# An attention and expert layer: the prologue moved into the first max pass, and attention results sent through memory and divided per batch

### What does this kernel compute?

```python
b, t, c = x.shape                       # 4, 1024, 128;  H = 16, HD = 8
xn = _layernorm(x, axis=-1)
# attention on xn
q, k, v = (proj(Wq, bq), proj(Wk, bk), proj(Wv, bv))
attn = jnp.einsum('bhqd,bhkd->bhqk', q, k) * scale + alibi
attn = jnp.where(causal, attn, jnp.finfo(x.dtype).min)
p = jax.nn.softmax(attn, axis=-1)
out = jnp.einsum('bhqk,bhkd->bhqd', p, v).transpose(0, 2, 1, 3).reshape(b, t, c)
out = out @ Wo + bo
# experts on xn: 8 experts, the best 2 of each token, hidden size 512
logits = flat_x @ Wr
top_vals, top_idx = jax.lax.top_k(logits, TOP_K)
g = jnp.einsum('nc,ech->neh', flat_x, Wg); u = jnp.einsum('nc,ech->neh', flat_x, Wu)
eo = jnp.einsum('neh,ehc->nec', jax.nn.silu(g) * u, Wd) * DEPTH_SCALE
# result: x + attention + sum of the two chosen experts' eo, weighted
```

### What does the change do?

Only batches 0 and 1 are normalised and projected ahead of the first max pass, with batch 0 in halves; the transposes, logits and projections of batches 2 and 3 stand as 18 pieces between the chunks of that pass, and their splits go to GpSimd during groups 0 to 3. The norm takes its moments from one instruction per token tile. The choice of experts is spread over groups 0 to 3 on VectorE, and the scatters start in group 5, from the token rows themselves. The two halves of each group's result are stored to memory as they are; once the four groups of a batch are there, one load brings them back with channels on partitions, the denominators are inverted, stored and spread by a load, and one multiplication divides the batch. Six of the eight output projections stand in the last group, two in the seventh expert tile. The biases of the values are added where the values are copied per group. In the diff, added functions that aren't shown (`store_split`, `split_first`, `take_later`) do for a half or a batch what the kernel before did in its prologue loops; `invert` is a wait for the denominators and a reciprocal of them.

```diff
...
-LATE_MAXIMA, EARLY_MAXIMA, LAST_RESULT, FIRST_RESULT = 1, 18, 9, 23
+LATE_MAXIMA, EARLY_MAXIMA = 1, 18
+
+
+
+PROJECTED_AT = (6, 11, 16, 21, 26, 31)
+PEELED = 7
+RECIPROCAL_IN, MULTIPLY_IN, PROJECT_IN = 1, 4, 6
+
+
+
+LATE_PIECES = (0, 1, 4, 5, 6, 8, 9, 12, 13, 16, 17, 20, 21, 22, 24, 25, 28, 29)
+
+
+
+COUNT_GROUP, COUNT_AT = 2, 4
+SCATTER_FROM = 5
+SCATTERS_AFTER = {3: 4, 8: 1, UNITS - 1: 1}
+MORE_SCATTERS_TO = SCATTER_FROM + 4
+PADS_IN = {0: range(0, 3), 1: range(3, 6), 3: range(6, 9)}
+assert PAD_LOADS == 9
+LATER_SPLITS = {2: 2, 4: 3}
...
-            if i == LAST_RESULT and g:
-                turns.append(("result", g - 1, 1))
-            if i == FIRST_RESULT:
-                turns.append(("result", g, 0))
-    return turns + [("result", G - 1, 1)]
+            if not ahead and i in PROJECTED_AT:
+                turns.append(("wo", g, i))
+    return turns
 
...
+            def place_results(g, hf):
+
+                sp.wait_ge(s_ocopy, g * 2 + hf + 1)
+                sp.dma_start(results[g, :, :, hf * HALF:(hf + 1) * HALF].rearrange("h w t -> (h w) t"),
+                             ot[hf][:, :]).then_inc(s_taken[hf], 16)
+
+            def gather_results(b):
+
+                for hf in range(2):
+                    sp.wait_ge(s_taken[hf], (b + 1) * NHG * TAKEN)
+                mine = results[b * NHG:(b + 1) * NHG].rearrange("g h w t -> (g h) w t")
+                if b:
+                    sp.wait_ge(s_stored, 16 * b)
+                sp.dma_start(den[:, :], mine[:, HD, :].rearrange("m (c t) -> m c t", t=P)).then_inc(s_den[b], 16)
+                sp.dma_start(attn[:, b * T:(b + 1) * T], mine[:, 0:HD, :]).then_inc(s_num[b], 16)
+
+            def store_reciprocals(b):
+
+                sp.wait_ge(s_recip, b + 1)
+                sp.dma_start(den_rows[b].rearrange("h (c t) -> (h c) t", t=P), den[:, :]).then_inc(s_stored, 16)
+
+            def spread_reciprocals(b):
+
+                sp.wait_ge(s_stored, 16 * (b + 1))
+                if b:
+                    sp.wait_ge(s_attn, b)
+                sp.dma_start(den_all, den_rows[b].unsqueeze(1).to_broadcast([H, HD, T])).then_inc(s_spread, 16)
 
             def expert_weights(e):
...
             for g in range(G):
                 place_maxima(g, 1)
+                if g:
+                    place_results(g - 1, 1)
+                if g == 0:
+                    sp.wait_ge(s_pad, 2)
+                for i in PADS_IN.get(g, ()):
+                    sp.dma_start(slots[i * PAD * P:(i + 1) * PAD * P, :].rearrange("(j p) c -> p j c", p=P),
+                                 padrow[:, :, :]).then_inc(s_padded, 16)
+                if g in LATER_SPLITS:
+                    store_later_split(LATER_SPLITS[g])
+                if g == WEIGHTS_FROM:
+                    sp.wait_ge(s_v_ps, 2 * B)
+                    for b in range(2, B):
+                        sp.wait_ge(s_split[b], STORED)
+                if WEIGHTS_FROM <= g < WEIGHTS_FROM + E:
+                    expert_weights(g - WEIGHTS_FROM)
                 if g + 1 < G:
                     place_maxima(g + 1, 0)
-                if g == 0:
-                    sp.wait_ge(s_v_ps, B)
-                if 1 <= g <= E:
-                    expert_weights(g - 1)
+                done = g // NHG - 1
+                if g % NHG == 0 and g:
+                    gather_results(done)
+                place_results(g, 0)
+                if g % NHG == 1 and g > NHG:
+                    store_reciprocals(done)
+                if g == G - 2:
+                    sp.wait_ge(s_vcopy, G)
+                    for b in range(B):
+                        sp.dma_start(xres[:, b * T:(b + 1) * T].rearrange("p (f m) -> p f m", f=2),
+                                     x[b].rearrange("(f p j) c -> p f (j c)", f=2, j=QT)).then_inc(s_xres, 16)
                 if g + 2 < G:
+                    if (g + 2) % NHG == 0:
+                        sp.wait_ge(s_split[(g + 2) // NHG], STORED)
                     sp.wait_ge(s_score, exps_of(g, 7))
                     load(g + 2, 0)
+                    if g % NHG == 1 and g > NHG:
+                        spread_reciprocals(done)
                     sp.wait_ge(s_score, exps_of(g, UNITS - 1))
                     load(g + 2, 1)
...
+            place_results(G - 1, 1)
+            gather_results(B - 1)
+            load_pair(Count(2))
+            store_reciprocals(B - 1)
+            spread_reciprocals(B - 1)
+            load_pair(Count(3))
...
+            def scatter(k):
+
+                r, n = divmod(k, NT)
+                if k == NT:
+                    pool.wait_ge(s_scatter[0], NT * 16)
+                    nc.gpsimd.tensor_copy(xn[:, :, C:ROW], meta[:, :, 1, 0:2]).then_inc(s_second, 1)
+                    pool.wait_ge(s_second, 1)
+                pool.indirect_dma_start(slots[:, :], bass.IndirectOffsetOnAxis(ap=slot_of[:, n, r:r + 1], axis=0),
+                                        xn[:, n, :], None).then_inc(s_scatter[r], 16)
...
+                read_chunk(0, i)
+            join_maxima(0)
+
+            choosing, placing = choose(), place()
+            for g in range(G):
+                ahead = g + 1 < G
+                for i in range(FILLS):
+                    if ahead:
+                        read_chunk(g + 1, i)
+                    if i % 4 == 2:
+                        settled()
+                        next(choosing if g < COUNT_GROUP else placing, None)
+                    if (g, i) == (COUNT_GROUP, COUNT_AT):
+                        take_counts()
+                    if i == 32 and g and g % NHG == 0:
+                        invert(g // NHG - 1)
+                    if i == 4 and g > NHG and g % NHG == 2:
+                        divide(g // NHG - 1)
+                    if not ahead and i < B:
+                        add_bias(i)
+                    if not ahead and i == B:
+                        dve.wait_ge(s_weights, 3 * E * 16)
+                        dve.wait_ge(s_owner, 1)
+                        dve.wait_ge(s_score, exps_of(G - 2, UNITS - 1))
+                        copy_weights(Count(0))
+                        copy_weights(Count(1))
+                        dve.wait_ge(s_xbo, B)
+                    if not ahead and i in PROJECTED_AT:
+                        dve.wait_ge(s_chunk, filled("wo", g, i))
+                        add_residual(PROJECTED_AT.index(i), ps[:, bank_of("wo", g, i), :])
+                if ahead:
+                    join_maxima(g + 1)
+
+            for s in range(2):
...
+                if peeled and s.c == RECIPROCAL_IN:
+                    invert(B - 1)
+                if peeled and s.c == MULTIPLY_IN:
+                    divide(B - 1)
+                if peeled and s.c == PROJECT_IN:
+                    for k in range(2):
+                        dve.wait_ge(s_wo, k + 1)
+                        add_residual(2 * B - 2 + k, ps[:, 4 + k, :])
...
+            pe.wait_ge(s_ident, 16)
+            for i in range(2):
+                transpose_tokens(0, i)
+            pe.wait_ge(s_wqk, 4 * 16)
+            for i in range(2):
+                for s in range(2):
+                    project(0, s, i)
+            pe.wait_ge(s_const, CONST)
+            route(0)
+            for i in range(2):
+                value(0, i)
+            for i in range(2):
+                transpose_tokens(1, i)
+            route(1)
+            for s in range(2):
+                for i in range(2):
+                    project(1, s, i)
+            for i in range(2):
+                value(1, i)
+
+            def later_pieces():
+
+                for b in range(2, B):
                     for i in range(2):
-                        last = nc.tensor.matmul(ps[:, 2 + 2 * s + i, :], w[:, :],
-                                                xt[b % 2][:, i * HALF:(i + 1) * HALF], start=True, stop=True)
-                    last.then_inc(s_qk_ps, 1)
-
-                if b:
-                    pe.wait_ge(s_v, 2 * b)
-                for j in range(BT):
-                    last = nc.tensor.matmul(ps[:, 6 + j // 4, (j % 4) * P:(j % 4 + 1) * P],
-                                            xt[b % 2][:, j * P:(j + 1) * P], wv_sb[:, :], start=True, stop=True)
-                last.then_inc(s_v_ps, 1)
-
-
-            pe.wait_ge(s_mask, 1)
-            pe.wait_ge(s_ones, 1)
...
                                             stop=(kt == (QT - 1 if hf == 0 else BT - 1)))
                 last.then_inc(s_pv, 1)
 
-            def transpose_result(g, hf):
-                pe.wait_ge(s_ocopy, g * 2 + hf + 1)
-                wait_bank(pe, "result", g, hf)
+            def project_heads(n, bank):
+
+                pe.wait_ge(s_attn, n // 2 + 1)
+                heads = attn[:, n * HALF:(n + 1) * HALF].rearrange("c (p j) -> c p j", j=QT)
                 for j in range(QT):
-                    last = nc.tensor.transpose(ps[:, bank_of("result", g, hf), j * P:(j + 1) * P],
```

(118 more changed lines are left out.)

673 lines of the change are left out of this document (362 added, 311 removed).

### What did one profiled run look like?

How to read it: one execution, slowest core, us unless ns; L and a number is a source line. 1 busy time by engine, 2 the same in 40 slices (tenths; PEclk the granted TensorE clock), 3 DMA queues, 4 the chain that set the end, 5 groups by cost and what they waited for, 6 DMA issues and landing times.

```text
span 774.6 us, 17771 instructions
## 1 busy us (share of the span) xinstructions
PE 702.5 (91%) x5610; PEld 434.4 (56%) x5611; DVE 591.3 (76%) x1773; ACT 436.6 (56%) x892; POOL 327.7 (42%) x625
## 2 busy tenths in 40 slices
PE   2973599999999999999999999998899999999980
PEld 2552134444444444444444443543699999999980
DVE  5697999888888988988988898882456666666645
ACT  3542037877777776777777777678543333333330
POOL 2354025543653563464456356447123333333330
PEclk9976559999999999999999999999999999999995
DMA  7779932145224324413211211203122222222218
GB/s 158 167 197 273 195 60 58 41 104 114 66 67 108 85 51 105 108 34 102 74 48 44 69 53 41 65 16 121 18 46 50 51 51 45 50 49 50 51 34 325
DMA packets 114493, 66.74 MB, mean 86 GB/s; under 512 B 65804, under 2 KB 102924, under 8 KB 114428
## 3 DMA queue, kind: packets, MB, share of 16 engines
q1 hardware_dynamic: 99596, 50.12, 27.7%
q10 hardware_dynamic: 10512, 6.89, 4.2%
q0 software_dynamic: 4320, 8.92, 3.5%
HBM read 41.30 MB, written 24.19 MB: 85 GB/s over the span
## 4 chain that ended last, share of the span: by engine, by line
PE 74%; DVE 9%; DMA 6%; issue 3%; ACT 3%; POOL 3%; SPq 1%; POOLq 0%; ACTq 0%; DVEq 0%
PE ps L1230 16%; PE ps L1084 15%; PE ps L1131 15%; PE ps L1113 14%; PE ps L1240 8%; PE ps L1142 2%; DMA ks<-alibi_parts 2%; DMA vall<-routed 2%; DMA qs<-mt 1%; DVE mx L926 1%; POOL prob_sb L599 1%; DVE junk L921 1%; ACT prob_sb L700 1%; PE ps L1049 1%; PE ps L1212 1%
## 5 line engine op out<-in xcount | busy, mean ns | idle before, releaser
L700 ACT ACTIVATE prob_sb<-ps 128x512 f32<-128x512 f32 (+1 forms) x608 | 307.4, 577 | 106.8 <-PE ps L1113 81.4
L921 DVE CUSTOM_DVE_ANT_0 junk<-ps,causal_sb 128x256 bf16<-128x256 f32 (+3 forms) x512 | 218.5, 486 | 40.2 <-PE ps L1084 37.4
L1084 PE MATMUL ps<-ks,qs 99*128 99x512 bf16 (+3 forms) x768 | 233.2, 341 | 9.9 <-DVE mx L921 7.6
L1113 PE MATMUL ps<-qs,ks 127*128 127x128 bf16 (+4 forms) x1152 | 226.0, 275 | 3.7 <-DMA qs<-mt 2.2
L926 DVE TENSOR_REDUCE mx<-ps 128x1 f32<-128x512 f32 x256 | 157.2, 681 | 7.0 <-PE ps L1084 5.7
L599 POOL TENSOR_SCALAR_AFFINE_SELECT prob_sb<-prob_sb 128x512 f32<-128x512 f32 x128 | 79.5, 633 | 188.6 <-ACT prob_sb L700 188.6
L1131 PE MATMUL ps<-prob_sb,vs 128*32 128x512 f32 (+3 forms) x1536 | 156.8, 496 | 0.6 <-POOL prob_sb L599 0.3
L1084 PEld LDWEIGHTS ps<-ks,qs 99*128 99x128 bf16 x768 | 70.8, 99 | 125.9 <-DVE mx L921 37.5
L1113 PEld LDWEIGHTS ps<-qs,ks 102*128 102x128 bf16 (+1 forms) x1152 | 101.6, 98 | 69.7 <-ACT prob_sb L700 10.5
L1230 PE MATMUL ps<-row_t,prob_sb 128*128 128x128 f32 x1136 | 138.4, 275 | 1.1 <-DVE row_t L974 1.1
L1230 PEld LDWEIGHTS ps<-row_t,prob_sb 128*128 128x128 f32 x1136 | 132.5, 192 | 1.3 <-issue 1.3
(11 more groups left out here) (133 smaller groups left out, 499.1 us busy)
## 6 DMA issues: line engine op xcount, KB each, us to landing
qs<-q_split SPq DMA_DIRECT2D x96, 96.0 KB
ks<-k_split SPq DMA_DIRECT2D x96, 96.0 KB
slots<-padrow ACTq DMA_DIRECT2D x9, 520.0 KB, 10.7
row_x<-slots SPq DMA_DIRECT2D x144, 32.0 KB
q_split<-weights SPq DMA_DIRECT2D x10, 256.0 KB, 4.8
q_split<-prob_sb SPq DMA_DIRECT2D x10, 256.0 KB, 4.0
weights<-in_L_attn_x SPq DMA_DIRECT2D x4, 512.0 KB, 5.0
weights<-in_L_ffn_Wg SPq DMA_DIRECT2D x8, 256.0 KB, 2.9
```

What stands on the lines that cost most here:

```text
L700: nc.scalar.activation(prob[u % PROBS][:, h:h + heads, 0:n], ps[:, score_bank(g, j), 0:heads * n].rearrange("p (c t) -> p c t", c=heads), ...
L921: ins = nc.vector.tensor_tensor_reduce(out=junk[bank][:, k * n:(k + 1) * n], in0=src, in1=causal_sb[:, HALF - n:HALF], scale=1.0, scalar=N ...
L1084: last = nc.tensor.matmul(ps[:, bank_of("chunk", g, i), k * n:(k + 1) * n], qs[g % 2][0:ROW_MAX, qt // QT, h + k, (qt % QT) * P:(qt % QT + ...
L1113: last = nc.tensor.matmul(ps[:, score_bank(g, j), k * n + lo - q0:k * n + hi - q0], ks[g % 2][0:rows, kt // QT, h + k, (kt % QT) * P:(kt % ...
```

### How fast was the old version?

| | |
|---|---|
| time, median of 3 | 776.27 us |
| profiled execution, its time / its span | 776.42 us / 774.6 us |
| TensorE busy / VectorE / ScalarE / GpSimd | 91% / 76% / 56% / 42% |
| TensorE busy, 0 to 100 us | 60.0 us |
| TensorE busy, 100 to 300 us / 300 to 535 us | 198.84 us / 231.14 us |
| granted TensorE clock, 66 to 100 us / 300 to 535 us | 0.53 / 1.00 of full speed |
| TensorE busy, 760 to 775 us (the final sum) | 0 us |

### What did the forecast say?

TensorE was taken to bound the kernel from about 110 us until the experts end, VectorE and waits before that. The terms 25 + 14 - 3 + 15 - 5 = 46 us accompanied a forecast of 728 us, range 710 to 744.

### Faster or slower?

New time over old: 0.956, so faster.

The changed kernel took 745.03 us in the median of four executions (738.76 to 753.67) against 775.91 us of the kernel before; the ratio is 0.956, with a 95% interval of 0.951 to 0.961. One execution, at 753.67 us, was disturbed and isn't in the ratio. The ratio is worth 0.044 x 776 = 34 us. The profiled execution took 738.76 us, so its trace shows a little more than that: 774.6 - 737.0 = 37.6 us of span.

A forecast was written before the change was run, and what follows sets the result against it.

The forecast's parts named there:

- prologue: Before group 0 and through its max pass: reads start near 40 us, pass takes 45 us, ending near 85; 25 us gained.
- result transposes: In the main groups, 128 transposes of results go from TensorE's path, 14.7 us of weight loads alone; about 14 us gained.
- choice of experts: Added to VectorE in groups 0 to 3, where 23.5 us a pass leave room; charged 3 us.
- transition: From last products to first expert matmul, 15.5 us: head transposes go, six output projections move into the last group; 15 us gained.
- first expert tiles: Early expert tiles wait for rows or for the last batch's four trips through memory; charged 5 us.
- way to slower: Results' stores delay group g+2's loads in one queue: 14 loads late by 7.41 us lose 104 us, about 834 us; slower 0.03.

### Why the kernel got faster, and by less than forecast

The main cause is the prologue. Before, VectorE could not read the first chunk until all four batches were projected and the experts chosen, at 86.84 us; after, it reads at 40.76 us, and in the profiled execution the first max pass ends at 72.5 us instead of 109.6, which is 37.1 of the 37.6 us gained. With the projections of batches 2 and 3 put back ahead of the first max pass, the kernel took 0.978 of the time before; with the choice of experts put back in one piece around the start of group 0, 0.973; with both, 770.1 us or 0.9903, against 0.956 of the changed kernel. So undoing these two moves takes 26.6 of the 34 us away, some 6 us of it because by the traces group 0 then ended later (142.5 us) than in the kernel before (136.2 us). What is left, 0.0097 x 776 = 7.5 us, is all that the results through memory, the other half of the change, and the quicker norm bring besides: in the profiled execution of the changed kernel the savings and costs behind the prologue cancel.

The prediction was 728 us, with a range of 710 to 744; the measured 745.03 us is one us above it (about 742 us by the ratio of 0.956). Its terms add up to 46 us, which gives 730 us and not 728. Direction and main mechanism were right; the terms of the sum were off in both directions.

- *The prologue was forecast to give 25 us.* The first max pass ended 37.1 us earlier in the profiled execution. The estimated start near 40 us was right (40.76); the pass took 31.7 us and not 45. That execution was a lucky one: of five traced kernels with this same prologue two ended the pass at 72.5 and 73.0 us, and three at 79.1 to 80.1 us, 29.5 to 30.5 us earlier than before. In those three VectorE's norm of the last two batches met GpSimd's splits of batch 1 and took 13.8 us instead of 6.2, so that the reads began at 46.4 to 46.8 us and not near 40. The forecast had no such term.
- *The result transposes were forecast to give about 14 us.* This was sound. Where VectorE has room, groups 5 to 14, ten groups gained 11.4 us, and in a run with eight transposes of a constant put into each group they took 11.1 us of it back (264.2 to 275.3 us).
- *The choice of experts was charged 3 us in groups 0 to 3, since reads of 23.5 us "leave room".* This step failed. A group takes 26.3 us when TensorE sets it, which leaves VectorE under 3 us, and the instructions of the spread work add up to 3.7 to 4.9 us in each of groups 0 to 3 and 2.5 in group 4. Reads and work make 27.2 us in group 1 and 28.3 in group 3, which ran at full clock and took 27.4 and 28.8 us. The five groups became 7.2 us longer, although their transposes had gone too. Some of that is TensorE's clock, 0.89 in group 0 and 0.94 in group 2: in another run, which changes only the projections at the end, group 0 ran at full clock and took 27.3 us instead of 29.8. With the choice of experts done in one piece around the start of group 0, groups 1 to 3 took 26.3 to 26.9 us. Spreading it was still a good bargain: in one piece it cost 13 us more.
- *The transition was forecast to give 15 us; it gave 4.4.* The gap between the last product and the first expert matmul did go as forecast, from 15.5 us to nothing (515.0 and 515.1 us). The step that failed is that the six projections moved into the last group were taken as free there. That group has no chunks, but TensorE still was on its path, and each projection took about 1.84 us (the mean of five in the chain) instead of about 0.95, since its stationary operand takes every fourth token: 329 ns for a weight load that takes 192 ns with adjacent tokens. Six of them are 11 us, and the last group to its last product grew from 23.8 to 34.8 us. In a run whose projections read adjacent tokens instead, a projection took 0.89 to 1.09 us, and the stretch from the last join of maxima to the first expert matmul fell from 34.9 to 29.3 us. The Trainium skill's "SBUF — State Buffer" (section "Door 1: The DMA port swizzle", the note on cachelines) says that SBUF has 16-byte lines and that each access which crosses to a new line pays; a stride of four fp32 values takes one value from each line, and the pair 329 and 192 ns agrees with the note's first half, though no other stride was run that would show the lines as the reason. The same note counts four fp32 as a stride that is still free, which these loads contradict; the measurement decides.
- *The first expert tiles were charged 5 us; they cost 8.1.* In the changed kernel three gaps between tile starts are too long by 2.7, 1.9 and 3.8 us. The first two are expert rows whose loads wait in one queue behind the last batch's trips through memory and VectorE's inversion of its denominators; in a run that issues these rows first the first eight tiles took 26.2 us instead of 29.0, so 2.8 of the 4.6 us went. The third is the last two projections, 3.73 us for both.
- *The way to slower was late loads of the next groups behind the results' stores, 7.41 us in each of 14 groups.* It did not come: in groups 5 to 14 TensorE was busy 263.18 of 264.2 us.

### What carries over to other kernels?

Work that moves off a serial start into a steady loop costs about what exceeds the slack there, and more where it makes TensorE wait long enough for its clock to fall, so take the slack per iteration from the engine that will carry it (here 26.3 - 23.5 us) and compare it with the work per iteration before calling it hidden. When an operand's layout changes so that a transpose can go, look up the access pattern with which the next instruction reads it: here a stride nearly doubled the price of the projection that was to profit. And when several parts of a change act on separate stretches, cut both traces at the same events and sum the stretches; the total alone would have hidden four terms that cancel. Where two executions of the same code differ, compare them instruction by instruction from the start before the clock is blamed: here, by the traces, a lower clock early on went with the faster pass, since it delayed GpSimd until VectorE was almost done.

### What did the runs show of the hardware?

TensorE's clock fell after short waits. In the changed kernel, TensorE waited from 142.87 to 143.96 us for the last reads, and soon after ran at half clock (1.2 instead of 2.4 GHz) for 3.4 us. The window of that stretch, and TensorE's timeline around it, in which a chunk's matmul takes 0.38 us before and 0.61 us after the wait:

```profile
144.40:147.80 3.40, 3.40 (x13) 0.73 (x6) 2.59 (x6) 0.73 (x2) 1.39 (x4) 0.50 0.03 6
```

```profile
142.27 0.38 PE L1356 MATMUL ps<-ks,qs 75*128 75x512 bf16 x1
...
143.96 0.27 PE L1367 MATMUL ps<-ident,mx 128*16 128x128 f32 x1 [1.09 <-DVE mx L1136]
...
145.88 0.61 PE L1356 MATMUL ps<-ks,qs 75*128 75x512 bf16 x1
```

In this trace the clock was 1.00 from 129.7 to 144.4 us, 0.50 for the 3.4 us, and 1.00 again to 159.8 us. The run with eight transposes of a constant in each group gave TensorE more to do, and in its trace the clock was full from 68 us to the end of the experts; whether the transposes did that was not tried apart. The Trainium skill's "TensorE: Matmul & The Clock Gate" (section "A second HAM failure mode: psum-queue depth-cycling") tells of a kernel whose short idles between groups of matmuls made the clock swing between its two levels. This trace agrees on the swing (1.00, 0.50, 1.00 after a wait of 1.09 us); the cycling through PSUM banks that the page has with it is not shown here.

VectorE and GpSimd slowed each other. The first max pass ended at 72.5 us in the changed kernel's trace and at 80.1 us in that of the run which only reorders the loads of expert rows, with the same code up to there. VectorE's norm of the last two batches and GpSimd's first split of batch 1, in the changed kernel:

```profile
32.83 6.17 DVE L977 TENSOR_SCALAR xn_all<-weights,prob_sb 128x128 f32<-128x128 f32 x16
```

```profile
36.78 2.13 POOL L643 TENSOR_TENSOR weights<-weights,attn 128x1024 f32<-128x1024 f32 x1 [7.75 <-ACT attn L794]
```

The same two in the other run:

```profile
33.03 13.84 DVE L976 TENSOR_SCALAR xn_all<-weights,prob_sb 128x128 f32<-128x128 f32 x16
```

```profile
34.20 2.19 POOL L642 TENSOR_TENSOR weights<-weights,attn 128x1024 f32<-128x1024 f32 x1 [4.87 <-ACT attn L793]
```

Of VectorE's 16 operations, those alone took 0.34 us each; those that ran beside one of GpSimd's took about as long as that one did (for example 2.15, 1.18 and 2.28 us beside 2.18, 1.04 and 2.12 us). In the changed kernel GpSimd started so late that only the last operation met it. In the other run seven did, and the first read came at 46.79 us instead of 40.76. Two more of the traced runs with this prologue are like the late one (GpSimd from 33.8 to 33.9 us, norm 13.8 us, pass to 79.1 and 79.2 us), and one lies between (norm from 33.38 us, GpSimd from 36.74 us, so three operations met it; norm 8.9 us, pass to 73.0 us). TensorE's clock was also at the lower level for longer in the pass of the late run than in that of the changed kernel:

```profile
45.40:48.80 3.40, 3.40 (x8) 1.54 (x7) 1.50 (x7) 1.25 (x3) 2.82 (x2) 0.50 1.07 296
```

```profile
39.00:56.10 17.10, 11.82 (x38) 7.93 (x39) 12.35 (x24) 2.13 (x5) 6.62 (x5) 0.50 0.92 196
```

Each of the two passes had another 3.4 to 3.5 us at half clock further on. Of the 7.6 us between the ends of the two passes 6.0 are there at the first read already, and TensorE waited 4.46 us for VectorE around it (until 47.53 us), so most of the difference is VectorE's delay and not the longer half clock. What moved GpSimd's start by 2.6 us, by the rows, is TensorE's clock earlier on: GpSimd waits for ScalarE's copies of batch 1, which wait for TensorE's projections, and from 23.5 to 27.0 us the granted clock was 0.50 in the two traces with the early end of the pass and 1.00 in the three with the late one. So, as far as these five traces go, a lower clock there brought an earlier end of the pass. All this can explain the changed kernel's spread of 738.76 to 746.09 us; what sets the clock at 23.5 us was not found, and no run made the splits wait for the norm.

In the last group GpSimd's four steps of splitting the maxima took 1.27, 1.28, 0.63 and 0.75 us, against 0.28, 0.42, 0.28 and 0.42 elsewhere, while VectorE added the output biases (5.15 us from 480.32) and copied expert weights. The kernel before has the same beside the same additions (4.73 us from 534.79): three small copies of GpSimd took 1.24, 1.17 and 1.19 us, against 0.30, 0.18 and 0.19 elsewhere. That they slow each other is read from the traces; no run took the overlap away.
